# The chain's matmul groups stand at half-slots from a table in place of a formula

## The chip, the cores and the metric

The kernel runs on the 8 cores of one Trainium2 chip. Cores 2b and 2b+1 share batch b: each computes half of its 1024 rows (every second row of a pair, so that causal work is even) and repeats what both need. There are no exchanges between cores. The metric is the device time of the slowest core in microseconds.

## The reference

```python
x: (4, 1024, 1024);  xn = layernorm(x)
# attention: 32 heads of 32, 8 key/value heads, rope, causal
s = softmax(rope(xn @ wq.T) @ rope(xn @ wk.T).T / sqrt(32) + mask) @ (xn @ wv.T) @ wo.T
# "chain": one vector per batch, from the last row alone
thought = layer_norm(xn)[:, -1, :] @ agg_w + agg_b
for _ in range(4):
    t = gelu(layer_norm(thought) @ d1_w + d1_b)        # 1024 -> 4096
    thought = thought + (t @ d2_w + d2_b)              # 4096 -> 1024
broadcast = thought @ bc_w + bc_b
out = layer_norm(xn + sigmoid(xn @ gate_w + gate_b) * broadcast)
return x + s * silu(out)
```

## The kernel before

Two programs are woven into one instruction order. The **main work** is a list of 244 slots (`SLOTS`): transposes of 8 tiles of x (`x`), products for keys, queries, values and gate (`k`, `q`, `v`, `g`), 160 score slots (`s`, 8 head groups g of 20 units, each with scores, exponential, probability times values; the row maxima of group g+1 are made beside it), three `tail` slots, the output products (`o`, four column chunks of four row tiles; `o7` adds the last head group to the first chunk), and `end`.

The **chain** is the recurrent vector work: 164 groups in strict order (`GROUPS`). A `burst` is one block of 1 MB of chain weights, 8 matmuls of 512 columns against a vector (`chain`, L1183); there are 136. A `sel` (L1198) turns a finished sum into columns, `mean` and `var` (L1189) are the two partition sums of a layer norm, `norm` has no matmul, `bc` (L1202) spreads the result over the partitions. Between them small steps run on DVE, ACT (copy of the sum, L758, and gelu) and POOL (the power, L635).

Weights come through a **ring** of 4 places of 1 MB (`RING`): the load of ring block n+4 is issued by SP when burst n has used its place (L528, `ring_used`). The last 5 blocks of d2 are loaded once into **kept** places (`KEPT`), straight after the ring load before them, and reused in the later steps; the first burst on a kept place waits until all five have landed. One queue, SP's, issues all loads and stores in program order: main weights (`raw`), query and key scratch, chain blocks.

Slots of kinds k, q, v, g, s, o have two **half-slots**: a group can stand between the halves of the slot's product (after the scores in an `s` slot) or behind the slot; `x`, `tail` and `o7` have the one behind. That makes 448 half-slots, numbered 0 to 447 below. All engines walk the same lists in order, so PE waits at a group whose data isn't there, and everything behind it on PE waits as well. The formula `place_chain` walks over the half-slots with fixed estimates of slot, load and latency times, and puts a group at the first half-slot by which it reckons it ready.

Some of the end hangs on where `bc` stands (`_bc`, its slot): the rows of x are loaded again one slot behind it (`AGAIN_AT`), the last chunk of output weights is prepared at the later of `_bc`+1 and (o,1,2) (`PREP`, W_O+3: ACT high part L748, DVE low part L895), and the final norms of the four row tiles start at the later of `_bc`+1 and (o,1,1) (`Z_AT`, every second slot; DVE L1058 to L1065, POOL L639 and L653). Within a slot DVE does PREP, then Z.

## Time and profile before

| | |
|---|---|
| median of 2 runs | 662.77 us (662.35 to 663.19) |
| the profiled execution | 657.74 us |
| its span (slowest core, core 1) | 655.9 us |
| spans of the cores | 636.8 to 655.9 us |
| PE busy | 541.8 us, 83% |
| DVE, POOL, ACT busy | 308.7, 221.7, 187.3 us |
| DMA moved | 171.9 MB, 262 GB/s over the span |

A busy PE is not PE at its peak: the clock granted to it is 1.2 or 2.4 GHz, and the mean granted clock of core 1 was 0.897 of full. The DMA share is that of the core's 16 DMA engines. The chain that ended last has PE in 51% of the span and DMA in 26%, most of it loads of chain weights.

### The profile page before, as it was taken

How to read it: one execution, taken by the hardware profiler on the slowest of the kernel's cores; microseconds unless marked ns; L12 is line 12 of the kernel's file. 1: busy time of each engine (PE TensorE's matmuls, PEld its weight loads, DVE VectorE, ACT ScalarE, POOL GpSimd, SP SyncE). 2: the span in 40 equal slices, each digit the busy share in tenths (PEclk: the TensorE clock that was granted, in tenths of full speed). 3: DMA queues.
4: the chain of work that ended last, by engine and by line, in shares of the span. 5: the costliest groups of instructions: out<-in, count | busy, mean ns of one | idle time of the engine just before them, and what ended most of it. 6: DMA issues, size and time to landing. Idle time of an engine off the chain costs nothing.

```text
span 655.9 us, 8946 instructions; the slowest of 8 cores (636.8 to 655.9 us)
## 1 busy us (share of the span) xinstructions
PE 541.8 (83%) x3501; PEld 297.1 (45%) x3501; DVE 308.7 (47%) x594; ACT 187.3 (29%) x305; POOL 221.7 (34%) x150
## 2 busy tenths in 40 slices
PE   3599977978759999959998999996979896797970
PEld 2466533635537776713342333323323321266970
DVE  5753323222101434305656577557365603428997
ACT  4451110312102100012332446432334542343320
POOL 4402210111000000012716486846256563913354
PEclk9699999899869999966979999996879798888995
DMA  8989999999999599997747999992899669844203
GB/s 249 305 278 278 307 323 295 323 334 311 322 268 294 201 317 331 311 292 251 274 120 272 304 360 266 329 312 109 250 322 329 263 213 321 320 150 184 65 1 128
DMA packets 30025, 171.91 MB, mean 262 GB/s; under 512 B 4128, under 2 KB 5024, under 8 KB 11808
## 3 DMA queue, kind: packets, MB, share of 16 engines
q1 hardware_dynamic: 29728, 171.28, 80.9%
q8 instruction: 28, 0.46, 0.3%
q10 hardware_dynamic: 256, 0.07, 0.0%
q14 instruction: 13, 0.11, 0.0%
HBM read 162.87 MB, written 8.39 MB: 261 GB/s over the span
## 4 chain that ended last, share of the span: by engine, by line
PE 51%; DMA 26%; DVE 11%; issue 5%; POOL 3%; ACT 1%; SPq 0%; DVEq 0%; POOLq 0%; ACTq 0%
DMA ring<-in_chain_w 17%; PE cp L1183 17%; PE pb L1083 14%; PE pa L1097 7%; PE pb L1141 5%; DMA kept<-in_chain_w 5%; PE pb L1108 4%; DMA raw<-in_main_w 3%; DMA kept<-in_x 2%; DVE junk L925 2%; DVE mxa L932 1%; POOL rstd L639 1%; PE pb L1122 1%; DVE hl_o L895 1%; PE tp L1198 1%
## 5 line engine op out<-in xcount | busy, mean ns | idle before, releaser
L819 ACT ACTIVATE pr<-pb 128x512 f32<-128x512 f32 (+1 forms) x160 | 86.1, 555 | 151.8 <-PE pb L1141 81.5
L628 POOL TENSOR_TENSOR acc<-acc,pr 128x1536 f32<-128x1536 f32 (+5 forms) x48 | 102.4, 2132 | 22.2 <-ACT pr L819 18.2
L925 DVE CUSTOM_DVE_ANT_0 junk<-pa,mask_q 128x256 bf16<-128x256 f32 (+1 forms) x128 | 66.7, 555 | 62.5 <-PE pa L1097 56.5
L1183 PE MATMUL cp<-ring,t_pad 128*4 128x512 f32 (+1 forms) x576 | 79.0, 642 | 15.2 <-DMA ring<-in_chain_w 12.3
L1083 PEld LDWEIGHTS pb<-hl,xt 128*128 128x128 f32 x576 | 73.5, 197 | 24.3 <-issue 20.5
L1097 PE MATMUL pa<-ks,qs 96*128 96x512 f32 (+1 forms) x192 | 74.9, 444 | 10.5 <-DVE mxa L925 5.4
L1083 PE MATMUL pb<-hl,xt 128*128 128x256 f32 x576 | 79.2, 293 | 2.7 <-DVE rt L911 1.7
L1083 PE MATMUL pb<-xt,hl 128*128 128x512 f32 x288 | 79.1, 423 | 2.6 <-DVE xt L889 2.6
L1141 PE MATMUL pb<-qs,ks 97*128 97x512 f32 (+1 forms) x160 | 71.0, 455 | 4.1 <-issue 4.1
L1083 PEld LDWEIGHTS pb<-xt,hl 128*128 128x128 f32 x288 | 55.3, 201 | 33.6 <-issue 21.9
L895 DVE TENSOR_TENSOR hl<-raw,hl 128x2048 fp32r<-128x2048 f32 x9 | 22.8, 2528 | 90.4 <-ACT hl L748 90.2
L1183 PE MATMUL cp<-ring,h_in 128*1 128x512 f32 x352 | 50.9, 663 | 15.2 <-DMA ring<-in_chain_w 15.2
L1097 PEld LDWEIGHTS pa<-ks,qs 96*128 96x128 f32 x192 | 35.5, 208 | 56.3 <-DVE mxa L925 21.5
L923 DVE TENSOR_REDUCE mxa<-pa 128x1 f32<-128x512 f32 x64 | 42.7, 689 | 31.9 <-PE pa L1097 30.6
L1141 PEld LDWEIGHTS pb<-qs,ks 97*128 97x128 f32 x160 | 33.1, 211 | 50.9 <-issue 31.3
L1083 PE MATMUL pb<-hl_o,yt 128*128 128x256 f32 x384 | 48.9, 290 | 3.5 <-POOL yt L650 3.5
L1083 PEld LDWEIGHTS pb<-hl_o,yt 128*128 128x128 f32 x384 | 47.8, 197 | 5.9 <-POOL yt L650 3.8
L1108 PE MATMUL pb<-pr,v_sb 128*32 128x64 f32 (+7 forms) x512 | 49.0, 458 | 0.9 <-ACT rinv L834 0.9
L1042 DVE RECIPROCAL rinv<-rinv 128x128 f32<-128x128 f32 x32 | 28.1, 919 | 20.2 <-ACT rinv L834 20.2
L683 POOL TENSOR_TENSOR r<-rt,r 128x1024 fp32r<-128x1024 f32 x4 | 9.5, 2373 | 77.4 <-ACT r L800 77.4
L624 POOL TENSOR_TENSOR acc<-pr 128x1792 f32<-128x1792 f32 x8 | 32.0, 3997 | 0.0
L1183 PEld LDWEIGHTS cp<-ring,t_pad 128*4 128x4 f32 (+1 forms) x576 | 9.8, 87 | 44.3 <-issue 26.4
(118 smaller groups left out, 487.3 us busy)
## 6 DMA issues: line engine op xcount, KB each, us to landing
ring<-in_chain_w SPq DMA_DIRECT2D x116, 1024.0 KB, 11.5
raw<-in_main_w SPq DMA_DIRECT2D x10, 1024.0 KB, 10.7
qs<-q_scratch SPq DMA_DIRECT2D x24, 256.0 KB, 10.2
kept<-in_chain_w SPq DMA_DIRECT2D x5, 1024.0 KB, 24.8
kept<-in_x SPq DMA_DIRECT2D x8, 512.0 KB, 6.7
q_scratch<-r SPq DMA_DIRECT2D x8, 512.0 KB, 15.5
raw_o<-in_main_w SPq DMA_DIRECT2D x4, 1024.0 KB, 8.9
k_scratch<-r SPq DMA_DIRECT2D x4, 512.0 KB, 13.1
```

The costliest lines, as they stand in the source:

```text
L624: nc.gpsimd.tensor_tensor(acc[:, :, SUB:OWN], piece(0)[:, :, SUB:OWN], piece(1), ALU.add).then_inc(add_done, 1)
L628: nc.gpsimd.tensor_tensor(acc[:, :, SUB * j:OWN], acc[:, :, SUB * j:OWN], piece(j), ALU.add).then_inc(add_done, 1)
L819: nc.scalar.activation(piece(j)[:, :, c0:c0 + w], st[n % len(st)][:, 0:REP * w] .rearrange("p (h t) -> p h t", h=REP), ACT.Exp, scale=SCAL ...
L895: nc.vector.tensor_tensor(two, raw_of(w), f32(one), ALU.subtract).then_inc(w2_done, 1)
L923: last = nc.vector.tensor_reduce(top, at_, AX.X, ALU.max)
L925: last = nc.vector.tensor_tensor_reduce(out=junk[:, k % 2, n * w:(n + 1) * w], in0=at_, in1=mask_q[:, 512 - w:512], scale=1.0, scalar=3 * ...
L1042: nc.vector.reciprocal(part, part).then_inc(rv_done, 1)
L1083: last = nc.tensor.matmul(bank, lhs[a](k), rhs[c](k), start=(k, a, c) == (0, 0, 0), stop=(k, a, c) == (KT - 1, 1, 0))
L1097: last = nc.tensor.matmul(pa[k % 2][:, m * w:(m + 1) * w], qs[g % 3][0:QR, h, i * P:(i + 1) * P], ks[g % 3][0:QR, k0:k0 + w], start=True, ...
L1108: last = nc.tensor.matmul(yp[h * HD:(h + 1) * HD, q0:OWN], v_sb[:, j, g * HD:(g + 1) * HD], p[:, h, :], start=(j == 0), stop=(j == NJ - 1))
L1141: last = nc.tensor.matmul(bank, ks[g % 3][:, j * P:(j + 1) * P], qs[g % 3][:, :, q0:q0 + w], start=True, stop=not diag)
L1183: last = nc.tensor.matmul(cp[r:r + rows, :], lhs(kh * PARTS + part), place[:, kh, nb * 512:(nb + 1) * 512], start=start, stop=stop)
```

## The change

The formula is replaced by a table of 164 half-slot numbers, one for each group. The groups, their order, the ring of 4 and the 5 kept blocks are the same, and so is the main work. With `bc` in another slot, the entries that hang on it move too.

```diff
@@ -167,77 +167,28 @@
-SLOT_US = {"x": 3.2, "k": 3.0, "q": 2.9, "v": 2.5, "g": 2.7, "s": 0.92, "tail": 0.3, "o": 2.6, "o7": 1.3}
...
 HALVED = ("k", "q", "v", "g", "s", "o")
+HALF_SLOTS = [(s, half) for s, slot in enumerate(SLOTS[:CHAIN_SLOTS]) for half in range(2) if half or slot[0] in HALVED]
+PLACES = [
+    0, 1, 4, 4, 4, 4, 5, 6, 6, 8, 8, 8, 8, 8, 11, 11, 11, 13, 14, 14, 23, 23, 25, 25,
+    29, 29, 32, 36, 37, 38, 38, 38, 45, 45, 45, 55, 55, 55, 58, 59, 60, 63, 71, 71, 71, 71, 71, 72,
+    72, 72, 72, 76, 78, 78, 78, 82, 85, 87, 88, 88, 91, 93, 93, 94, 95, 96, 96, 98, 105, 110, 112, 113,
+    116, 124, 126, 129, 134, 134, 135, 135, 135, 135, 135, 135, 138, 139, 142, 142, 146, 148, 148, 156, 156, 165, 165, 168,
+    168, 192, 192, 194, 202, 206, 206, 206, 209, 214, 220, 226, 238, 238, 242, 248, 256, 256, 256, 256, 256, 256, 256, 256,
+    256, 259, 262, 264, 264, 268, 276, 276, 278, 281, 281, 294, 296, 298, 308, 316, 319, 334, 334, 334, 334, 336, 358, 360,
+    366, 368, 392, 392, 392, 414, 414, 414, 414, 414, 414, 414, 414, 414, 416, 422, 425, 430, 430, 441,
+]
...
 def place_chain():
     chain = [([], []) for _ in SLOTS]
-    now, last, last_burst, taken, landed = START_US, 0.0, -1.0, [], {}
...
-    assert not todo, len(todo)
-    return chain, now
-
-
-CHAIN, END_US = place_chain()
+    for group, place in zip(GROUPS, PLACES, strict=True):
+        s, half = HALF_SLOTS[place]
+        chain[s][half].extend(group)
+    return chain
+
+
+CHAIN = place_chain()
```

The same numbers for the formula's placement, as far as they matter below (s,g,u is the score slot of group g, unit u):

| groups | before | after |
|---|---|---|
| bursts 0 to 3 | 12, 12, 13, 16 | 5, 6, 6, 8 (k and x slots) |
| sel, mean, var, norm after burst 3 | 18 to 21 | 8 (all) |
| bursts 4 to 9 | 22, 22, 22, 23, 25, 27 | 11, 11, 11, 13, 14, 14 |
| bursts 10 to 19, sel, burst 20 | 28 to 43, 45, 48 | 23 to 38, 38, 38 |
| bursts 24, 25, 26 | 52, 53, 55 | 55, 55, 55 (end of the last q slot) |
| bursts 27 to 30 | 57, 59, 61, 62 | 58, 59, 60, 63 (v slots) |
| bursts 31 to 35 (kept) | 64, 66, 68, 70, 72 | 71 (all; end of the last v slot) |
| sel, mean, var, norm | 74 to 77 | 72 (all; inside (g,0,0)) |
| bursts 36 to 39 | 78 (all; inside (g,0,3)) | 76, 78, 78, 78 |
| bursts 52 to 55 | 103, 103, 104, 108 | 105, 110, 112, 113 ((s,0,0) is 104, 105) |
| step 2 layer norm: last burst, next burst | 141, 159 | 135, 146 |
| step 3: last burst, next burst | 279, 297 | 256, 268 |
| bursts 91 to 99 | 264, 270, 274, 279 (six) | 256 (all nine) |
| bursts 116 to 119 | 375, 375, 375, 380 | 358, 360, 366, 368 |
| bursts 120 to 122 | 385, 390, 395 | 392 (all; (s,7,4)) |
| bursts 123 to 131 | 400, 404, 409, 414 (six) | 414 (all nine; (s,7,15)) |
| sel, bursts 132 to 135 | 420, 423, 423, 423, 425 | 416, 422, 425, 430, 430 |
| `bc` | 433, slot (o,0,3) | 441, slot (o,1,2) |
| stretches of 5.5 score slots or more without a burst | four, 33 slots in all | nine, 78.5 slots in all |
| `AGAIN_AT`; PREP of W_O+3; `Z_AT` | (o7); (o,1,2); (o,1,1), then every second slot | (o,1,3); (o,1,3); (o,1,3), then every second slot |

## Rows read from the trace of the kernel before

**Rows 1.** Span and mean granted clock of the slowest core

```profile
core 1: 655.9 us, clock 0.897
```

**Rows 2.** Page, part 1: busy us, share of the span, instructions

```profile
PE 541.8 (83%) x3501; PEld 297.1 (45%) x3501; DVE 308.7 (47%) x594; ACT 187.3 (29%) x305; POOL 221.7 (34%) x150
```

**Rows 3.** Core 1 by stretches: length, each engine busy, granted clock, DMA share

```profile
24.00:154.30 130.30, 110.89 (x560) 65.84 (x560) 46.68 (x74) 25.41 (x31) 19.68 (x20) 0.93 0.99 308
40.00:44.00 4.00, 4.00 (x36) 1.90 (x38) 1.29 (x2) 1.11 (x3) 0.00 (x0) 1.00 0.49 156
154.30:190.00 35.70, 21.18 (x148) 14.85 (x148) 5.62 (x6) 5.78 (x10) 2.39 (x1) 0.80 1.00 305
222.90:285.30 62.40, 57.67 (x450) 42.56 (x446) 22.90 (x57) 6.21 (x6) 1.89 (x2) 1.00 1.00 320
```

**Rows 4.** Timeline of the SP queue, its one issue: start, us, what

```profile
203.56 1.12 SPq L482 DMA_DIRECT2D ks<-k_scratch  x2
```

**Rows 5.** Chain that ended last, the kept blocks: start, us, what

```profile
157.22 30.93 DMA kept<-in_chain_w
```

**Rows 6.** Timeline of PE from 172 to 224 us, idle before in brackets

```profile
188.19 1.89 PE L1183 MATMUL cp<-kept,h_in 128*1 128x512 f32 x8 [10.87 <-DMA kept<-in_chain_w]
...
199.33 3.13 PE L1083 MATMUL pb<-hl,xt 128*128 128x256 f32 x24
...
219.32 3.62 PE L1183 MATMUL cp<-ring,t_pad 128*4 128x512 f32 x32
```

**Rows 7.** Page, part 6: issues, size and median us to landing

```profile
qs<-q_scratch SPq DMA_DIRECT2D x24, 256.0 KB, 10.2
```

**Rows 8.** Timeline of all engines from 268 to 300 us

```profile
279.14 0.27 PE L1283 MATMUL tp<-ident,mxa 128*16 128x128 f32 x1
...
281.67 2.25 SPq L482 DMA_DIRECT2D ks<-k_scratch  x4
...
285.29 0.77 PE L1141 MATMUL pb<-qs,ks 97*128 97x512 f32 x1 [4.06 <-issue]
...
294.09 1.19 PE L1097 MATMUL pa<-ks,qs 96*128 96x256 f32 x4 [3.01 <-issue]
```

**Rows 9.** Stretches of the scores stage, columns as in rows 3

```profile
329.90:344.90 15.00, 14.80 (x77) 7.05 (x77) 9.10 (x29) 6.09 (x12) 3.08 (x4) 0.71 0.33 81
354.70:394.60 39.90, 38.05 (x272) 14.44 (x271) 26.83 (x68) 17.34 (x34) 28.73 (x15) 1.00 1.01 340
396.20:403.00 6.80, 6.19 (x41) 3.57 (x40) 4.81 (x14) 5.74 (x10) 3.07 (x3) 1.00 1.03 259
441.20:458.60 17.40, 12.44 (x60) 6.58 (x60) 12.45 (x27) 6.03 (x12) 9.99 (x6) 0.72 0.34 141
```

**Rows 10.** Timeline of PE from 440 to 468 us

```profile
448.06 0.35 PE L1189 MATMUL tp<-lsum,onesd 128*128 128x1 f32 x2 [2.82 <-DVE lsum L898]
```

**Rows 11.** Waits from 521 to 574 us: total, times, longest

```profile
PE cp L1183 <- DMA ring<-in_chain_w: 8.7, 4, 5.7
```

**Rows 12.** Timeline of PE from 532 to 576 us

```profile
558.39 1.89 PE L1183 MATMUL cp<-ring,h_in 128*1 128x512 f32 x8 [5.69 <-DMA ring<-in_chain_w]
...
573.99 2.74 PE L1183 MATMUL cp<-ring,t_pad 128*1 128x512 f32 x12 [2.88 <-DVE t_pad L989]
```

**Rows 13.** Timeline of all engines from 566 to 656 us, the end

```profile
597.94 37.73 PE L1083 MATMUL pb<-hl_o,yt 128*128 128x256 f32 x300 [3.55 <-POOL yt L650]
...
603.62 2.28 DVE L895 TENSOR_TENSOR hl_o<-raw_o,hl_o 128x2048 fp32r<-128x2048 f32 x1
...
605.82 1.21 DVE L1058 TENSOR_TENSOR gate<-gate,bcast 128x1024 f32<-128x1024 f32 x1
605.93 0.33 SPq L460 DMA_DIRECT2D raw_o<-in_main_w  x1
...
610.87 1.92 ACT L748 ACTIVATE hl_o<-raw_o 128x2048 fp32r<-128x2048 f32 x1 [3.57 <-DMA raw_o<-in_main_w]
...
615.14 2.28 DVE L895 TENSOR_TENSOR hl_o<-raw_o,hl_o 128x2048 fp32r<-128x2048 f32 x1
```

56 lines of the change are left out of this document (removed).

## The prediction

> **What bounds the kernel now.** I read the spans first [rows 1]: the slowest core is core 1 and its clock is high nearly all the time, so what is to be found is waiting. The page's first part [rows 2] says that PE is busy in 541.8 of 655.9 us and no other engine in half of them. The stretches [rows 3] then split the run. From 24 to 190 us the 16 DMA engines are busy at a share of 0.99 to 1.00: this stretch is bound by transfers, and PE stands 20 us (24 to 154) and 14.5 us (154 to 190) beside them. The only hole is at 40 to 44 us, at 0.49, 2.0 us lost. From 222.9 to 285.3 us, the gate products, PE is busy in 57.7 of 62.4 us. In the scores PE leads: a stretch where bursts lie evenly (354.7 to 394.6) has PE busy in 38.1 of 39.9 us at full clock, and the last stretch of the chain (521 to 574) again waits on transfers, 8.7 us in four waits [rows 11]. The end, from 597.9 us on, is a sequence on DVE [rows 13].
>
> **The early chain, half-slots 0 to 55: nothing, by transfers.** The table puts bursts 0 to 9 up to 13 half-slots earlier, where x and the first weights are only arriving. PE will stand there: burst 2 stands where its block has not landed, the first step's sel, mean and var stand in one half-slot, and I reckon that the main work falls some 12 us behind by half-slot 24 (about 80 us). But at half-slot 55 both placements have used bursts 0 to 26 and done the same main work, so the same bytes have passed, and the queue was never empty but for the 2.0 us at 40 us [rows 3]. Earlier use of the first four places fills that hole. I take 2 us forward for the landing of the kept blocks. PE has room for its delay: half-slots 24 to 55 are 31 x 1.55 us (half of the 3.13 of a product slot) and 15 bursts at 0.9 us (3.62 us for four) [rows 6], 62 us, so it could be there at 142 us, and was there at 154.3.
>
> **The kept blocks, half-slots 55 to 78: -10 us.** Five kept loads are issued when burst 26 is used, the same half-slot 55, and the last lands at 188.15 us (157.22 + 30.93 [rows 5]). PE waited 10.87 us for them at burst 31 [rows 6], with slots v4 to v7 still to do. The table puts all five bursts behind v7, so these four slots, 4 x 3.1 us [rows 6], run while the loads land. New sequence: landing at 188.2 - 2 = 186; five bursts, the first at 1.9 us (low clock) and four at 1.0 [rows 6], 191.9; half a slot, 1.6; then sel, mean and var in one half-slot. No row has these three together; the bounds are 0 (all as spread out as now) and 8.3 us (what the most delayed norm stretch has beyond its work, below [rows 9]). I take 3.5, nearest to sums of its small steps. Then the other 3 half-slots' worth and a half of the gate slots, 9.1 us, and bursts 36 to 39, 4 us: 210 us. What follows at once is the first maxima of group 0, and these need q and k from scratch. Their loads were issued at 203.56 us [rows 4] with 10.2 us to landing [rows 7], from 204.7 on that is 215, less 2 to 4 us because the q stores leave earlier. So PE goes on at about 212.5 instead of 222.9 (219.32 + 3.6 [rows 6]): -10, bounds -6 and -13. The gate products behind it are bound by PE, hold the same 16 bursts before the last slot's end, and shift along.
>
> **Into the scores: -1 us.** The first score waited 6.1 us from the turn of the maxima (279.14) to 285.29 [rows 8], which goes through ACT and a small DMA. Bursts 52 and 53 lay in that wait; now they stand behind it, +1.9. But SP no longer has to wait for them before it issues k of group 1 (281.67), whose late landing held PE for 3.01 us at 294.09 [rows 8]: it leaves 2.4 us earlier and with two blocks fewer ahead, -3. Sum -1, bounds -3 and +2.
>
> **The middle of the scores, half-slots 110 to 358: +8 us.** PE leads here, so taking the chain forward gains nothing by itself; the same bursts cost the same. What can change is how PE waits and its clock. Rows: the even stretch 354.7 to 394.6 has 28 slots and 12 bursts in 39.9 us, so 1.0 us a slot with bursts taken off at 1.0. The stretch 329.9 to 344.9 with no burst and a norm in it took 15.0 us for 8.5 slots at a mean granted clock of 0.71, 6.5 us over; 441.2 to 458.6 took 17.4 for 9 slots at 0.72, 8.3 over [rows 9], of which 2.82 is one wait for `mean` [rows 10]. The table gives the two norms less room (5.5 and 6 slots from burst to burst where there were 9), sel to mean half a slot: I add 1.5 us each, +3, bounds 0 and +8. It also leaves longer stretches without bursts, nine instead of four. In such a stretch PE has only main work, and DVE, busy 26.8 us of 39.9 in the even stretch [rows 9], has near as much to do as PE, so that small waits appear where a burst covered them. I price one more stretch lost to the low clock, +5; bounds -2 and +25. Against this price stands a page: the Trainium skill, "TensorE: Matmul & The Clock Gate", section "A second HAM failure mode: psum-queue depth-cycling", says that frequent micro-idles of PE between groups of matmuls make its clock swing between the two levels. The low clock in both burst-free stretches agrees; by that rule every long stretch would be lost, the rival below; with no such effect the sum would be 5 us less.
>
> **The last step, half-slots 358 to 422: -11 and -2 us.** Old bursts 120 to 122 and 125 waited for their loads, the last of them queued behind main weights and two tiles of x: 8.7 us [rows 11], 5.69 of it before burst 125 at low clock after [rows 12]. In the table bursts 116 to 119 come 11 to 17 half-slots earlier, so loads of 120 to 123 are issued during (6,7) to (6,12) and have landed before half-slot 392. Bursts 123 to 131 stand together at (7,15); the loads of 124 to 126 are issued at (7,4), behind W_O+1 and x (2 MB). At 320 GB/s [rows 3] a block is 3.3 us, so these five take 16.5 us, and one load alone has 4.9 us to landing (605.93 to 610.87 [rows 13]); before burst 126 PE has 3 slots, 3 bursts, 11 slots and 3 bursts, about 20 us. I leave a wait of 1.5 us. Sum: -8.7 + 1.5, and -3.8 because bursts and scores after these waits ran at the low clock (1.89 us a burst for 0.9 [rows 6, 12]): -11, bounds -13 and -4. The sum of the last step then waited 2.88 us for DVE before burst 132 [rows 12], behind the low part of W_O; now sel stands ahead of that DVE work and two bursts less directly behind: -2, bounds -3 and +1.
>
> **The end: -0.5 us.** Bursts 133 to 135, in a row at low clock before, now stand among the output slots. Two of them lay before the last values (2.74 us for one and a half [rows 12]): the values are done 3.4 us sooner. With `bc` out of slot (o,0,3) DVE and PE no longer do it ahead of the x statistics, and the wait of 3.55 us before `o7` (597.94 [rows 13]) goes: the low part of W_O+2 (603.62) moves 4 us towards the values. Against it: PREP of W_O+3 now stands in the same slot as the first norm and DVE does it first. Its load is issued when the part before is finished (605.93), ACT takes it at 610.87 for 1.9 us, DVE 2.3 us more [rows 13]. So the first norm starts about 9.3 us behind the end of the part of W_O+2 instead of at once (605.82), while the 2.3 us that stood between first and second norm (615.14) are spared: net +7 - 4 = +2.9. With -3.4: -0.5, bounds -4 and +8. `bc` itself, ready some 5.5 us behind the end of that part, is covered by this wait; without it it would cost 3 us. The load of x again stands behind W_O+3 and is needed 15 us later: nothing.
>
> **Sum.** -10 - 1 + 8 - 11 - 2 - 0.5 = -16.5 us. The profiled execution took 657.74 us, 1.9 more than its span; it becomes 641.2. The median of the runs is 662.77, 1.0076 times as much, so 646 us.
>
> **The rivals.** (a) *All the waits go and nothing comes in their place*: the clock holds, middle -2 instead of +8: 657.74 - 26.5 = 631.2, 636 us. For it: 396.2 to 403, six slots without bursts, had full clock and took 6.8 us [rows 9]; against: the two stretches at 0.71 and 0.72. (b) *The gain is given back in the middle*: three stretches lost at 6.5 us: 641.2 + 14.5 = 655.7, so 661 us, or 654 with two. (c) *Slower*: one mechanism, the clock in burst-free stretches. There are five more of them, at 6.5 to 8.3 us each 32 to 42 us, against 24.5 us of gains: +8 to +17, so 671 to 680 us. It decides from the fourth stretch lost. By the page named above this is what would happen. For it: those same two stretches; against: PE's idle time in them is mostly at the norms, and the new long stretches mostly have none. (d) *The transfers don't follow*: the early half-slots leave the queue empty, and the kept blocks land as late as before or later: the -10 becomes 0, 656 us. Against: by count of bytes, at every half-slot up to 55 one load at least is waiting.
>
> **Chances.** Forecast (640 to 651) 0.45; (a) 0.17; (b) and (d), 652 to 661, 0.28; (c) 0.10. The range that holds 8 in 10 reaches over (a) and most of (b): 633 to 661. A measurement here can tell 2% (13.3 us) from no change, so faster means under 649.5: three quarters of the forecast, all of (a) and little else, 0.56; slower means over 676, part of (c), 0.05; the rest 0.39.
>
> **What would show it.** No wait over 4 us for kept blocks behind v7; maxima of group 0 near 212 us; first score near 275; no waits for ring loads of over 2 us from (6,12) on; burst 123 to 131 in one row; the first norm about 9 us behind DVE's part of W_O+2. It is wrong if the kept blocks land after 190, if the granted clock in half-slots 168 to 192 and 319 to 358 falls to the low level, or if the norm steps idle PE for over 5 us each.

## The result and the profile after

The changed kernel takes 631.0 us (median; 623.2 to 644.0), the kernel before 662.6 us beside it. The ratio is **0.948 [0.945, 0.952]**, 34 us by 662.6: faster than the 646 forecast, and 2 us below the low end of the range. In some executions, the profiled one of the changed kernel among them (cores 4 and 5, from 128 to 288 us), cores of a die ran at a lowered granted clock for a while; the medians of the times take these executions in and the ratios leave them out.

The spans of cores 1 and 5 of the changed kernel, the slowest being core 5 (answers to [rows 1]), and core 1 over its whole span, as PE, PEld, DVE, ACT, POOL busy (answers to [rows 2]):

```profile
core 1: 612.9 us, clock 0.930
...
core 5: 630.7 us, clock 0.887
```

```profile
0.00:612.90 612.90, 517.93 (x3501) 296.13 (x3501) 302.32 (x594) 186.19 (x305) 222.59 (x150) 0.93 0.85 280
```

The same 3501 matmuls keep core 1's PE busy for 517.9 us where it was 541.8, and its idle time falls from 114.1 to 95.0 us: the change removes both waiting and matmuls at the low clock. I read rows on core 1 and, where numbers are compared, medians over the eight cores:

| up to | before | after | what this interval adds to the difference |
|---|---|---|---|
| burst 26 ends | 152.2 | 151.4 | -0.8 |
| first maxima | 221.8 | 214.2 | -6.8 |
| first score | 280.4 | 275.4 | +2.6 |
| score (0,12) | 310.9 | 296.4 | -9.5, with one burst more |
| score (6,12) | 515.3 | 498.8 | -2.0, with four more |
| last values | 570.4 | 537.9 | -16.0, with five fewer |
| first norm, its second DVE step | 598.4 | 574.0 | +8.1 |
| end | 647.2 | 620.3 | -2.5 |

The column adds up to -27 us and not to the 34 of the ratio. Over the six cores other than 4 and 5 the end moves from 647.3 to 617.3 us, -30; where the rest arises the profiles don't tell.

Places first, PE's rows of the changed kernel on core 1, idle before them in brackets:

```profile
176.25 4.47 PE L1134 MATMUL cp<-kept,h_in 128*1 128x512 f32 x40
183.88 0.35 PE L1140 MATMUL tp<-lsum,onesd 128*128 128x1 f32 x2 [0.75 <-DVE lsum L849]
...
204.31 0.74 PE L1048 MATMUL pa<-ks,qs 96*128 96x256 f32 x4 [2.21 <-DMA qs<-q_scratch]
...
268.95 0.76 PE L1092 MATMUL pb<-qs,ks 97*128 97x512 f32 x1 [5.24 <-DMA qs<-mt]
```

The wait of 10.87 us for the kept blocks [rows 6] is gone: the five bursts (x40) start without one, 4.47 us in a row (on other cores with at most 1.1 us). The first norm step costs two waits of 0.75 us, the second at 184.98. The first maxima wait 2.21 us for q, the gate that the prediction named. The first score waits 5.24 us, bare of bursts now (4.06 us behind two bursts before [rows 8]).

The stretches between the same scores, first before, then after: length, PE, PEld, DVE, ACT, POOL busy (instructions), granted clock, DMA share, GB/s. The borders are scores (0,0), (0,12), then (1,12), (4,0), (5,9) and (6,12); 331.1 to 368.5 is a part of (1,12) to (4,0):

```profile
285.30:314.70 29.40, 25.38 (x102) 8.49 (x102) 10.51 (x31) 6.63 (x12) 6.36 (x3) 0.66 0.82 263
...
354.30:424.00 69.70, 66.22 (x471) 25.52 (x469) 47.18 (x116) 33.16 (x62) 49.84 (x26) 1.00 1.00 321
424.00:482.80 58.80, 50.19 (x331) 18.76 (x329) 35.72 (x77) 18.97 (x36) 27.43 (x16) 0.88 0.74 227
482.80:521.80 39.00, 34.94 (x211) 13.25 (x211) 24.06 (x49) 16.02 (x30) 20.89 (x12) 0.85 0.93 343
```

```profile
268.90:291.00 22.10, 21.76 (x109) 8.05 (x110) 10.24 (x31) 6.64 (x12) 6.70 (x3) 0.80 0.83 271
...
331.10:368.50 37.40, 33.47 (x243) 13.29 (x242) 23.75 (x63) 18.29 (x35) 25.54 (x14) 1.00 0.99 319
331.10:409.30 78.20, 71.17 (x529) 27.99 (x527) 46.45 (x121) 32.97 (x64) 52.14 (x27) 1.00 1.00 323
409.30:459.00 49.70, 42.51 (x280) 15.69 (x279) 32.90 (x73) 18.48 (x35) 25.20 (x15) 0.93 0.86 274
459.00:491.40 32.40, 31.28 (x202) 12.61 (x202) 20.36 (x50) 17.37 (x32) 20.53 (x11) 0.90 0.65 250
```

The scores (0,0) to (0,12) are done in less busy time and with less idle: 102 matmuls in 25.4 us at clock 0.66, 109 in 21.8 at 0.80. The stretch 331.1 to 368.5 holds the burst-free half-slots 168 to 192 that were to lose the clock, and has it at 1.00. The other stretch that the prediction named, half-slots 319 to 358, stood at the low level for 3.4 to 6.8 us of some 30 on each core, as in the kernel before (3.4 to 10.2 of 32 to 36). One stretch is slower: (1,12) to (4,0), where the table has 25 bursts and the formula 19, takes 3.5 us more once the bursts are taken off at 0.92 us each (medians 52.3 and 55.8), on core 1 at clock 1.00 and a DMA share of 1.00 in both; PE waits 3.9 us for ring loads there, and before it waited for none (medians). Over the whole run a core spent 112 us at the low level before and 90 after (medians).

PE's rows in the last step, and what sets the first norm, all of the changed kernel:

```profile
516.73 3.61 PE L1134 MATMUL cp<-ring,h_in 128*1 128x512 f32 x32
520.16 4.47 PE L1134 MATMUL cp<-kept,h_in 128*1 128x512 f32 x40
```

```profile
550.80 2.29 DVE L846 TENSOR_TENSOR hl_o<-raw_o,hl_o 128x2048 fp32r<-128x2048 f32 x1 [0.23 <-ACT hl_o L699]
558.09 0.69 DVE L948 TENSOR_TENSOR bcast<-tp,bcast 128x512 f32<-128x512 f32 x1 [4.99 <-PE tp L1153]
...
560.83 4.53 DVE L846 TENSOR_TENSOR hl_o<-raw_o,hl_o 128x2048 fp32r<-128x2048 f32 x1
565.29 1.21 DVE L1009 TENSOR_TENSOR gate<-gate,bcast 128x1024 f32<-128x1024 f32 x1
```

Bursts 123 to 131 stand in one row (x32 and x40) without a wait (at most 1.4 us for a load on other cores), where the last step had 8.7 us of waits for loads, 5.69 of it before burst 125 [rows 11, 12]. At the end the first norm (565.29) comes 12.2 us behind the part of W_O+2 (553.1): `bcast` and the part of W_O+3 stand ahead of it, as reckoned, 3 us later than reckoned.

### The profile page after: what moved, and what is told of

The parts are those of the page before. It is cut to its first block, busy times and chain, and to the rows that moved or that the text cites. A ratio compares the mean times of both kernels' runs of the same rounds, so it can differ in the third digit from the quotient of the medians.

```text
span 630.7 us, 8945 instructions; the slowest of 8 cores (610.3 to 630.7 us)
## 1 busy us (share of the span) xinstructions
PE 538.5 (85%) x3501; PEld 309.8 (49%) x3501; DVE 302.0 (48%) x594; ACT 185.9 (29%) x305; POOL 222.3 (35%) x150
## 4 chain that ended last, share of the span: by engine, by line
PE 44%; DMA 25%; DVE 11%; POOL 8%; issue 5%; ACT 4%; SPq 2%; DVEq 0%; ACTq 0%; POOLq 0%
PE pb L1034 13%; PE cp L1134 13%; DMA ring<-in_chain_w 13%; PE pa L1048 6%; DMA q_scratch<-r 6%; PE pb L1092 4%; POOL acc L579 4%; PE pb L1059 3%; DMA qs<-q_scratch 2%; DMA kept<-in_x 2%; DMA qs<-mt 1%; SPq L491 1%; DVE mxa L883 1%; PE pb L1073 1%; POOL rstd L590 1%
## 5 line engine op out<-in xcount | busy, mean ns | idle before, releaser
L770 ACT ACTIVATE pr<-pb 128x512 f32<-128x512 f32 (+1 forms) x160 | 84.4, 555 | 114.8 <-PE pb L1092 69.6
L579 POOL TENSOR_TENSOR acc<-acc,pr 128x1536 f32<-128x1536 f32 (+5 forms) x48 | 102.9, 2144 | 25.4 <-ACT pr L770 21.7
L1034 PEld LDWEIGHTS pb<-hl,xt 128*128 128x128 f32 x576 | 83.1, 229 | 18.2 <-issue 16.9
L1034 PE MATMUL pb<-hl,xt 128*128 128x256 f32 x576 | 87.2, 317 | 0.0
L1048 PE MATMUL pa<-ks,qs 96*128 96x512 f32 (+1 forms) x192 | 71.1, 429 | 5.8 <-DVE mxa L876 2.3
L1034 PEld LDWEIGHTS pb<-xt,hl 128*128 128x128 f32 x288 | 60.3, 214 | 30.6 <-issue 12.3
L1092 PE MATMUL pb<-qs,ks 97*128 97x512 f32 (+1 forms) x160 | 64.4, 424 | 4.3 <-DMA qs<-mt 4.3
L1134 PE MATMUL cp<-ring,h_in 128*1 128x512 f32 x352 | 48.2, 642 | 6.9 <-DMA ring<-in_chain_w 6.1
L1059 PE MATMUL pb<-pr,v_sb 128*32 128x64 f32 (+7 forms) x512 | 46.5, 440 | 2.0 <-ACT pr L770 1.5
L1092 PEld LDWEIGHTS pb<-qs,ks 97*128 97x128 f32 x160 | 31.5, 202 | 27.3 <-issue 19.5
L862 DVE TENSOR_TENSOR rt<-pb,cs 128x512 f32<-128x512 f32 x24 | 14.9, 682 | 37.7 <-PE pb L1034 37.7
L1134 PEld LDWEIGHTS cp<-ring,t_pad 128*4 128x4 f32 (+1 forms) x576 | 10.2, 86 | 45.5 <-issue 25.3
```

The lines of the kernel that those rows point to most:

```text
L579: nc.gpsimd.tensor_tensor(acc[:, :, SUB * j:OWN], acc[:, :, SUB * j:OWN], piece(j), ALU.add).then_inc(add_done, 1)
L770: nc.scalar.activation(piece(j)[:, :, c0:c0 + w], st[n % len(st)][:, 0:REP * w] .rearrange("p (h t) -> p h t", h=REP), ACT.Exp, scale=SCAL ...
L1034: last = nc.tensor.matmul(bank, lhs[a](k), rhs[c](k), start=(k, a, c) == (0, 0, 0), stop=(k, a, c) == (KT - 1, 1, 0))
L1048: last = nc.tensor.matmul(pa[k % 2][:, m * w:(m + 1) * w], qs[g % 3][0:QR, h, i * P:(i + 1) * P], ks[g % 3][0:QR, k0:k0 + w], start=True, ...
L1059: last = nc.tensor.matmul(yp[h * HD:(h + 1) * HD, q0:OWN], v_sb[:, j, g * HD:(g + 1) * HD], p[:, h, :], start=(j == 0), stop=(j == NJ - 1))
L1092: last = nc.tensor.matmul(bank, ks[g % 3][:, j * P:(j + 1) * P], qs[g % 3][:, :, q0:q0 + w], start=True, stop=not diag)
```

## The experiments

Times are ratios to the kernel before, measured beside it; the changed kernel was not measured again beside them, so a comparison with it goes through two ratios. In the diffs `old` is the formula's placement written as a table and `new` the changed kernel's. "Net" is a stretch's length less 0.92 us for each burst in it, and milestones and stretches are medians over the cores of the profiled execution.

### The change in four steps

```diff
-PLACES = old
+PLACES = old[:42] + new[42:51] + old[51:]
```

> The kernel before with one part of the change: bursts 31 to 35 behind v7 (half-slot 71), their sel, mean and var at 72, all else at the old places. By the prediction's term the load time of the kept blocks is covered by v4 to v7, 10 us less than before (0.985 of before, 652 to 653 us). Rival (d), the transfers decide and the gate stage waits for q and k from scratch anyway: 0 to -4 us (0.994 to 1.000). The trace of the changed kernel shows the first maxima 8 us earlier in the median of the cores, so I lean to -8.

Only bursts 31 to 35 and their norm step are moved. Measured: 0.992 [0.988, 0.996], -5 us. The bursts end 4.5 us behind the landing (20.4 before), the first maxima start at 218.0 (221.8) and the first score at 279.6 (280.4). Half of the gain is lost again on the way to the first maxima, as core 1 shows:

```profile
213.01 1.04 PE L1134 MATMUL cp<-ring,t_pad 128*4 128x512 f32 x8 [3.24 <-DMA ring<-in_chain_w]
...
217.68 1.22 PE L1048 MATMUL pa<-ks,qs 96*128 96x256 f32 x4 [0.95 <-DMA qs<-q_scratch]
```

PE comes earlier and waits for the ring load of burst 39 and for q: together 2.8 to 5.2 us on the eight cores, 4.6 in the median.

```diff
+PLACES = new[:55] + old[55:]
```

> The table's places up to burst 39, the old ones behind. It differs from k1_kept in bursts 0 to 30, up to 13 half-slots earlier. By the prediction these are worth 2 us or nothing, since transfers bound that stretch: same as k1_kept within 2 us. Rival: the earlier use keeps more loads in flight and the queue moves more per us (core 1 moved 335 GB/s against 308 and was at half-slot 55 13.7 us sooner): 5 to 10 us less than k1_kept.

Measured: 0.993 [0.988, 0.998]: with all early places moved too, the same as with the kept bursts alone. The early chain is worth nothing, as forecast.

```diff
+PLACES = new[:142] + old[142:]
```

> The table's places up to the sel behind burst 115, the old ones behind. Against k2_early it adds bursts 40 to 115, the middle of the scores. The prediction's term: +8 us (low clock in long stretches without bursts, norms with less room), less 1 us at the first scores. The slower rival: +20 and more. What the two traces suggest, after the fact: 12 to 16 us less, half of it at the first scores (k of group 1 issued before bursts 52 and 53, and less low clock behind), the rest because the clock is high in more of the stage.

Measured: 0.974 [0.968, 0.980]. From the entry into the scores up to the sum after burst 115 the table gives 1.9%, -12.5 us. I had +7 for this (-1 and +8). This is where the prediction fails most, and the experiments below look into it.

```diff
+PLACES = new[:158] + old[158:]
```

> The table's places up to burst 131, the old ones for the last sel, bursts 132 to 135 and bc. Against k3_mid it adds bursts 116 to 131. The prediction's term: -11 us (8.7 us of waits for ring loads and their low clock). Rival: the loads of bursts 124 to 126 come as late as before and the wait moves to the front of the block of nine: -3 us. Against the changed kernel it undoes the tail: the prediction has the tail at -2.5 us in all, the trace suggests that the tail costs 3 to 6 us, so k4_last would be 3 to 6 us faster than the changed kernel (0.943 of before).

Its four executions scatter from 626.9 to 645.9 us, so there is no ratio. In the profile (6,12) to the last values takes 45.7 us, against 56.6 with the kernel above, of which three more bursts already done ahead are 2.8: about -8 us for the last step. From (6,12) to the end it takes 122.5 us, the changed kernel 121.5: the values come 6.6 us sooner there and the rest takes 5.6 longer. So the places of the tail are worth about -1 us (forecast -2.5).

### The end

```diff
-    366, 368, 392, 392, 392, 414, ..., 425, 430, 430, 441,
+    366, 368, 392, 392, 392, 414, ..., 425, 430, 430, 437,
```

> The changed kernel with bc at half-slot 437, slot (o,1,0), in place of 441: the first norm goes back to slot (o,1,1), ahead of DVE's low part of W_O+3. The prediction has that order at +7 us for the first norm and 2.3 spared behind it; from the last values to the first norm the traces have 28 us before and 36 after. If DVE's order is the cause: 4 to 6 us less than the changed kernel (0.940). Rival: the first output product gates everything, no difference (0.948).

`bc` goes to (o,1,0), so that the first norm stands ahead of the part of W_O+3. Measured: 0.945 [0.942, 0.948] (changed kernel 0.948 [0.945, 0.952]). DVE's rows:

```profile
557.90 2.29 DVE L846 TENSOR_TENSOR hl_o<-raw_o,hl_o 128x2048 fp32r<-128x2048 f32 x1 [0.25 <-ACT hl_o L699]
...
562.95 3.37 DVE L1009 TENSOR_TENSOR gate<-gate,bcast 128x1024 f32<-128x1024 f32 x1 [0.25 <-DVE bcast L948]
```

The norm starts 2.8 us behind the part of W_O+2 (560.2), not 12.2, and the values to first norm take 30.0 us, not 36.9. But the part of W_O+3 now stands between the first two norms (8.1 us becomes 10.3). From the last values to the end the profiles have 3 us less, which the two ratios don't tell from nothing: the order in which DVE works was rightly read, its price is small.

### The entry into the scores

```diff
-    72, 72, 72, 76, ..., 94, 95, 96, 96, 98, 105, 110, 112, 113,
+    72, 72, 72, 76, ..., 94, 95, 96, 96, 98, 103, 103, 112, 113,
```

> The changed kernel with bursts 52 and 53 back at half-slot 103, in the wait before the first score. By the prediction: -1.9 us for filled waiting, +3 us for k of group 1 issued behind them, so 1 us slower than the changed kernel. By the traces (22.1 us from first score to (0,12) with 7 bursts against 29.4 with 6, clock 0.80 against 0.66) the late landing also costs low clock: 4 to 8 us slower (0.957). If the size comes from elsewhere in the stretch: no difference.

Bursts 52 and 53 are put back into the wait before the first score, in the changed kernel. Measured: 0.959 [0.952, 0.967], +7 us (± 6) on the changed kernel. PE's row on core 1 and the stretch (0,0) to (0,12):

```profile
272.68 0.55 PE L1048 MATMUL pa<-ks,qs 96*128 96x256 f32 x1 [9.17 <-issue]
```

```profile
262.40:290.60 28.20, 18.54 (x93) 7.27 (x94) 10.32 (x31) 6.52 (x12) 6.70 (x3) 0.76 0.80 245
```

The first score is earlier, but k of group 1 is not there: 9.17 us on this core, 5.6 to 9.2 over the eight. (0,0) to (0,12) goes from net 14.1 back to 22.5 us, its time at the low clock from 4.6 to 13.7.

The same from the other side, in the kernel before: the bursts stay in the wait, and only SP's turn is changed.

```diff
+                if slot == ("g", D // CW - 1, NQ - 1):
+                    sp.wait_ge(g_done, 4 * NQ)
+                    load_k(1)
-                    if g == 0:
-                        sp.wait_ge(g_done, 4 * NQ)
-                        load_k(1)
-                    else:
+                    if g:
```

> The kernel before with the load of k of group 1 issued by SP in slot (g,3,3), ahead of the loads that wait for bursts 52 and 53, instead of in (s,0,0); no group moves. The prediction has the late landing at 3 us. By k7_b52 (7 us) it costs that with the low clock behind it: 3 to 6 us less than before (0.993). If the bursts' place and not the order of the loads was the cause: no difference (1.000).

Measured: 0.991 [0.988, 0.994], -6 us, with every chain group where it was. SP's first issue of k, and the stretch from the first score to (0,12):

```profile
278.22 1.06 SPq L482 DMA_DIRECT2D ks<-k_scratch  x2
```

```profile
283.10:305.00 21.90, 19.68 (x101) 6.76 (x102) 10.34 (x31) 6.63 (x12) 6.29 (x3) 0.92 1.02 345
```

k leaves at 278.2, not 281.7 [rows 8]; the wait of 3.01 us for it is gone, and so is most of the low clock around it: the same twelve scores take 21.9 us at 0.92, not 29.4 at 0.66. But the 3.01 us are core 1's, the shortest of the eight waits: on the others PE waited 3.5 to 7.2 us for k in the kernel before, 5.7 in the median of all. In the median, too, the stretch is 7.5 us shorter, 4.7 us of it idle time of PE and 2.8 busy time, with 3.7 us at the low level instead of 13.7. This is about half of what the stretch up to (6,12) gains.

### The burst-free stretches

```diff
-    ..., 142, 146, 148, 148, 156, 156, 165, 165, 168, 168, 192, 192, 194, 202, 206, 206, 206, ...
+    ..., 142, 146, 150, 154, 158, 162, 166, 170, 174, 178, 182, 186, 190, 194, 198, 202, 206, ...
```

> The changed kernel with bursts 68 to 83, 84 to 99 and 100 to 115 spread evenly between the same first and last half-slots of each step (4, 2.8 and 4.4 half-slots apart). By the slower rival, where stretches without bursts lose the clock, this is faster by 5 us or more. By the traces (331 to 394 us of the changed kernel, with a stretch of 12 slots without a burst, has clock 1.00) the clock is the same and the time within 2 us; if the table's places are fitted to when loads land and when PE waits, even places are 3 to 6 us slower.

Bursts 68 to 115 stand evenly. Measured: 0.967 [0.959, 0.975], slower than the changed kernel by 2%. It waits for loads in (2,0) to (4,0), which takes 77.1 us and not 67.7; on core 1 this one and another of 4.71 us at 372.43:

```profile
409.18 1.88 PE L1134 MATMUL cp<-ring,h_in 128*1 128x512 f32 x7 [5.50 <-DMA ring<-in_chain_w]
```

An even spread makes PE wait for loads that the table's gaps give time to land, 8.8 us of such waits in (2,0) to (4,0) for 3.7 (medians), and on this core each of the two long ones is followed by a burst at the low clock (here seven matmuls in 1.88 us).

```diff
-    ..., 142, 146, 148, 148, 156, 156, 165, 165, 168, 168, 192, 192, 194, ...
+    ..., 142, 146, 146, 146, 146, 166, 166, 166, 166, 186, 186, 186, 186, ...
```

> The changed kernel with the same 48 bursts in twelve blocks of four, 7 to 11 score slots without a burst between them. By the slower rival (each long stretch without bursts costs 6.5 to 8.3 us of low clock) 30 us and more slower than the changed kernel. If only waits of PE bring the clock down: each block finds its four loads landed, so within 3 us of the changed kernel, but with the queue idle between blocks.

Blocks of four, 7 to 11 slots without a burst between them. Measured: 0.970 [0.964, 0.977]. The loss is in (1,12) to (4,0), net 65.0 us against 55.8, and it is made of waits for loads, of which this is one of seven on core 1:

```profile
373.86 1.89 PE L1134 MATMUL cp<-ring,t_pad 128*4 128x512 f32 x8 [1.41 <-DMA ring<-in_chain_w]
```

PE waits 8.5 us for ring loads in this stretch, 3.9 in the changed kernel (medians). It is at the low level there for 7.2 us where the changed kernel has none, and each time this starts within 5 us of the beginning of such a wait, or at the norm step at the stretch's end. So a block of four doesn't find its loads landed, as was expected of it, and it is the waits and not the gaps between the blocks that bring the low clock.

```diff
-    ..., 135, 135, 138, 139, 142, 142, 146, ..., 256, 259, 262, 264, 264, 268, ...
+    ..., 135, 135, 141, 144, 147, 150, 153, ..., 256, 262, 265, 268, 271, 274, ...
```

> The changed kernel with the room of the kernel before around the norms of steps 2 and 3: last burst to next burst 9 score slots instead of 5.5 and 6, mean, var and norm three half-slots apart. The prediction priced the less room at +3 us, so this would be 3 us faster than the changed kernel. By the traces the stretch without bursts around a norm is where the kernel before idled and had its low clock (0.71 and 0.72); if the length of that stretch is the cause, this is 3 to 8 us slower. If neither, the same (0.948).

The norm steps of steps 2 and 3 get 9 slots of room, bursts 68 to 71 and 100, 101 follow. Measured: 0.956 [0.949, 0.962], no better than the changed kernel. By stretches it is not so plain: (4,0) to (4,16), behind the second of the two norm steps, is 2.7 us shorter, 3.4 us at the low level for 6.8, and (0,12) to (1,12) is 1.9 us longer, with 3.1 us of waits for ring loads for 0.8. So the price of less room is refuted for the two norms together, not for each.

### The turns of the maxima

In the last group of maxima before (6,12), the kernel before (DVE's joining of the two halves, L932, POOL's long addition, PE's transpose of the maxima):

```profile
512.87 3.97 POOL L624 TENSOR_TENSOR acc<-pr 128x1792 f32<-128x1792 f32 x1
512.88 3.99 DVE L932 TENSOR_TENSOR mxa<-mxa 128x8 f32<-128x8 f32 x1
...
516.92 0.28 PE L1283 MATMUL tp<-ident,mxa 128*16 128x128 f32 x1 [2.58 <-DVE mxa L932]
```

and the same place after:

```profile
485.86 0.17 DVE L883 TENSOR_TENSOR mxa<-mxa 128x8 f32<-128x8 f32 x1
...
486.25 4.01 POOL L575 TENSOR_TENSOR acc<-pr 128x1792 f32<-128x1792 f32 x1
...
488.44 0.28 PE L1234 MATMUL tp<-ident,mxa 128*16 128x128 f32 x1
```

The join of 8 elements a partition takes 0.17 us when it starts ahead of POOL's addition, and 3.99, the whole of it, when it starts 0.01 us behind. The eight joins take 0.17, 1.82, 2.82, 0.17, 2.26, 0.17, 3.98, 3.99 us before and 0.17, 2.49, 2.54, 0.17, 0.53, 3.63, 3.99, 0.17 after, the same on every core within 0.3 us: the change moves the last one ahead of its addition (and the sixth behind one). The Trainium skill, "SBUF — State Buffer", section "Who interferes with whom", says that a DVE instruction with two SBUF inputs contends with a POOL one that reads SBUF, and that whichever issues first keeps the other out; the two rows at 512.87 agree, 3.97 against 3.99 us. Three kernels try it.

```diff
-    ..., 320, 325, 329, 335, 340, 345, 351, 355, 360, 366, ...
+    ..., 320, 325, 329, 335, 340, 345, 347, 349, 350, 366, ...
```

> The kernel before with bursts 112 to 115 at half-slots 345, 347, 349 and 350 instead of 345, 351, 355 and 360, so that no burst stands between (6,3) and (6,12), as in the table. The changed kernel spends 7.6 us there after bursts are taken off, the kernel before 12.7. If the shift of PE against POOL's addition makes the join of the maxima escape it: 4 to 5 us less than before (0.993), and the join of group 7 takes 0.17 instead of 3.99 us. If the gain there needs the rest of the table: no difference, or slower by the waits for the loads of the closer bursts.

The kernel before, with bursts 112 to 115 at 345, 347, 349 and 350. Measured: 0.989 [0.981, 0.997], beside a kernel before that scattered more than elsewhere (661.5 to 692.7 us), so the place is read rather than the ratio.

```profile
515.04 0.17 DVE L883 TENSOR_TENSOR mxa<-mxa 128x8 f32<-128x8 f32 x1
...
515.74 0.27 PE L1234 MATMUL tp<-ident,mxa 128*16 128x128 f32 x1
```

Three bursts moved ahead of the join are enough: 0.17 us and no wait, net of (6,4) to (6,12) 12.7 to 8.2 us (7.6 in the changed kernel).

```diff
-                    nc.vector.tensor_tensor(mxa[:, 0, :, 2:4], mxa[:, 0, :, 2:4], mxa[:, 1, :, 2:4], ALU.max
-                                            ).then_inc(mx_ready, 1)
+                    nc.vector.tensor_reduce(mxr[:, :, 2:4], mxa[:, :, :, 2:4].rearrange("p a h i -> p h i a"),
+                                            AX.X, ALU.max).then_inc(mx_ready, 1)
```

> The kernel before with one DVE operation changed in form: the two partial row maxima of a group are joined by a reduce with one SBUF input into a tile of its own, not by a maximum of two SBUF inputs. In the trace of before this operation of 0.17 us takes 1.8 to 3.99 us for five of the eight groups, each time it starts beside a large addition on POOL, and PE then waits up to 2.58 us at the turn with low clock behind it. If DVE stands behind POOL because of the two inputs: 5 to 10 us less than before (0.989). If it stands whatever the form: 1.000, and the reduce shows the same lengths.

The kernel before, with the join as a reduction of one SBUF input. Measured: 0.988 [0.979, 0.998], beside the same scattered kernel before; its 657.1 us by the 662.6 of the other comparisons would be 0.992. The groups of instructions at that line, before and here (busy, mean ns), and the place that answers to the rows above:

```profile
L932 DVE TENSOR_TENSOR mxa<-mxa 128x8 f32<-128x8 f32 x8 | 15.4, 1922 | 0.3
```

```profile
L933 DVE TENSOR_REDUCE mxr<-mxa 128x8 f32<-128x16 f32 x8 | 1.4, 173 | 0.3
```

```profile
502.97 0.17 DVE L933 TENSOR_REDUCE mxr<-mxa 128x8 f32<-128x16 f32 x1
...
502.97 4.02 POOL L625 TENSOR_TENSOR acc<-pr 128x1792 f32<-128x1792 f32 x1
...
504.36 0.28 PE L1284 MATMUL tp<-ident,mxr 128*16 128x128 f32 x1
```

It starts at the same moment as POOL's addition and takes 0.17 us. All eight joins do, 15.4 us of DVE become 1.4, and (4,16) to (5,9) and (6,4) to (6,12) are 2.5 and 4.8 us shorter.

```diff
-    366, 368, ..., 414, 414, 416, 422, 425, 430, 430, 441,
+    366, 368, ..., 414, 414, 416, 422, 425, 430, 430, 437,
-                    nc.vector.tensor_tensor(mxa[:, 0, :, 2:4], ...
+                    nc.vector.tensor_reduce(mxr[:, :, 2:4], ...
```

> The same change of form in k5_bc (the changed kernel with bc at 437). Its turns still wait 2.7 us in (4,8) and (5,8). If the form is the cause: 4 to 7 us less than k5_bc (0.937). If not: 0.945.

The changed kernel with both finds, `bc` at (o,1,0) and the reduction. Measured: **0.930 [0.917, 0.943]** (621.7 us, 616.7 to 627.5), the fastest kernel of the study. The kernel before had a median of 669.5 us beside it; by the 662.6 of the other comparisons the ratio would be 0.938. (4,0) to (6,12) takes 76.1 us, 81.9 in the changed kernel.

### The norm step between (4,0) and (5,9)

What (4,16) to (5,9) gains (5.5 us net) isn't a join: the seventh takes 4 us in both kernels. But the norm step before it meets POOL too. The kernel before, core 1 (PE's wait behind the second row is the 2.82 us of [rows 10], the one behind the fourth 2.15 us, then four bursts take 5.54 us):

```profile
444.26 3.43 POOL L628 TENSOR_TENSOR acc<-acc,pr 128x1536 f32<-128x1536 f32 x1 [2.90 <-ACT pr L819]
...
444.42 3.30 DVE L987 TENSOR_TENSOR th<-th,vec 128x8 f32<-128x8 f32 x1
...
453.79 5.38 POOL L628 TENSOR_TENSOR acc<-acc,pr 128x1280 f32<-128x1280 f32 x2
453.89 2.81 DVE L959 TENSOR_TENSOR cen<-cen,vec 128x8 f32<-128x8 f32 x1
```

and the changed kernel, where the step stands 26 half-slots earlier and POOL's additions there are short (768 elements and less):

```profile
405.99 1.81 POOL L579 TENSOR_TENSOR acc<-acc,pr 128x768 f32<-128x768 f32 x1 [4.90 <-ACT pr L770]
...
407.30 0.53 DVE L938 TENSOR_TENSOR th<-th,vec 128x8 f32<-128x8 f32 x1
```

Its wait for the mean is 0.16 us. Two kernels move single groups of this step in the kernel before.

```diff
-    279, 285, 288, 291, 294, 297, 297, 297, 297, 306, ...
+    279, 284, 288, 290, 294, 297, 297, 297, 297, 306, ...
```

> The kernel before, with the sum (sel) of the norm step after burst 99 at half-slot 284 instead of 285, and its var at 290 instead of 291; nothing else moves. In the kernel before, DVE's addition of 8 elements with two SBUF inputs (L987) starts 0.16 us behind a POOL addition of 3.43 us and takes 3.30 us, PE waits 2.82 us for the mean behind it; L959 starts 0.10 us behind another POOL addition and takes 2.81 us, PE waits 2.15 us for maxima behind it, and four bursts follow at the low clock (5.54 us for 3.6). Theory A (the norm step is slow because its small steps stand behind POOL's additions): half a slot earlier they start ahead of them; L987 and L959 take 0.2 to 0.6 us, both waits of PE go below 1 us, (4,0) to (5,9) takes 52 to 56 us (59.6 before, medians), ratio 0.988 to 0.994. Theory B (the norm step's room and the missing bursts make it slow, or the clock falls there whatever waits): the small steps may be short but the stretch stays at 58 us or more, ratio 0.998 to 1.002. It would say nothing if the additions move along and the small steps stay long.

Measured: 1.002 [0.998, 1.005]. The addition of 8 elements was still 0.17 us behind POOL's and took 3.29. But at the end of the norm step two steps now stand behind additions, where there was one, and PE's wait grows from 2.15 to 3.91 us, (4,16) to (5,9) from 28.3 to 29.8:

```profile
448.71 2.59 DVE L909 TENSOR_SCALAR cen<-cen,lrs 128x8 f32<-128x8 f32 x1
...
451.54 2.25 DVE L911 TENSOR_TENSOR t_pad<-cen,vec 128x8 f32<-128x8 f32 x1
...
454.75 0.79 PE L1048 MATMUL pa<-ks,qs 96*128 96x512 f32 x1 [3.91 <-DVE mxa L876]
```

```diff
-    279, 285, 288, 291, 294, 297, 297, 297, 297, 306, ...
+    279, 282, 288, 291, 294, 297, 297, 297, 297, 306, ...
```

> The kernel before, with one entry changed: the sum (sel) of the norm step after burst 99 stands at half-slot 282 instead of 285. Half a slot earlier had not been enough: DVE's addition (L938 there, L987 before) still began 0.17 us behind POOL's and took 3.29 us. One and a half slots earlier it should begin about 1 us ahead of POOL's addition. Theory A (DVE's two-input step behind POOL's addition makes the wait): it takes 0.17 us, PE's wait for the mean falls from 2.82 to under 0.5 us, (4,0) to (4,16) is 2 to 3 us shorter (31.3 us before, median), ratio 0.994 to 0.998. Theory B (the wait comes from the room between sum and mean, or PE waits elsewhere for as long): the wait for the mean may go, but (4,0) to (4,16) keeps 31 us, ratio 0.999 to 1.001.

Measured: 0.998 [0.994, 1.001].

```profile
447.03 0.17 DVE L938 TENSOR_TENSOR th<-th,vec 128x8 f32<-128x8 f32 x1
...
450.35 2.76 DVE L921 TENSOR_TENSOR sq<-cen 128x8 f32<-128x8 f32 x1
...
453.44 0.56 PE L1140 MATMUL tp<-lsum,onesd 128*128 128x1 f32 x2 [2.58 <-DVE lsum L849]
```

The addition is free, 0.17 us, and no wait for the mean is left; but without it the square, two steps on, comes behind the same POOL addition, takes 2.76 us, and PE waits 2.58 us for the variance. The wait was handed on, one stretch is 1.0 us shorter, and the whole is not told from no change. So theory A's mechanism is in the rows, and its price in the ratio is not.

### Attempts that gave nothing

```diff
-    336, 358, 360, 366, 368, 392, ...
+    336, 366, 366, 366, 368, 392, ...
```

> The changed kernel with bursts 116 and 117 at half-slot 366, behind the turn of the maxima in (6,8), where the table has them just ahead of it (358, 360). The trace of before has a wait of 2.58 us at this turn and low clock for 10.2 us behind it, the changed kernel neither. If the two bursts cover it: the wait returns, 2 us and 3 to 5 us of low clock, 4 to 6 us slower. If DVE is late by its own work whatever PE does: no difference beyond 1 us.

Bursts 116 and 117 moved behind the last turn, to see whether it was they that covered it: 0.957 [0.951, 0.962], (6,4) to (6,12) net 7.4 us, its join at 0.17. They covered nothing there; the join's moment decides. The kernel is 6 us slower than the changed one all the same (± 4), 2.5 of them from (6,12) to the last values; the rest lies in stretches whose places are the same.

```diff
-    268, 276, 276, 278, 281, 281, ..., 319, 334, 334, 334, 334, 336, ..., 430, 430, 441,
+    268, 276, 276, 278, 280, 281, ..., 319, 320, 320, 334, 334, 336, ..., 430, 430, 437,
```

> The changed kernel with bc at 437 (as k5_bc), burst 104 at 280, ahead of the turn in (4,8), and bursts 112 and 113 at 320, ahead of the turn in (5,8). The changed kernel still waits 2.7 us at each of these turns, with 3.4 and 6.8 us of low clock. If bursts cover them: 4 to 8 us less than k5_bc (0.935). If their loads come too late for the new places: no gain.

Single bursts shifted into the waits at the turns in (4,8) and (5,8), with `bc` at (o,1,0): 0.948 [0.942, 0.954]. The joins stay as long (3.65 and 3.99 us). (4,0) to (4,16) gains 2.5 us net with 3.4 us at the low level for 6.8, so here a burst does cover a wait; but the neighbouring stretches give it back.

```diff
-    96, 96, 98, 105, 110, 112, 113,
+    96, 96, 98, 103, 103, 112, 113,
+                if slot == ("g", D // CW - 1, NQ - 1):
+                    sp.wait_ge(g_done, 4 * NQ)
+                    load_k(1)
```

> k15_both with bursts 52 and 53 in the wait ahead of the first score (103) and SP's load of k of group 1 ahead of the loads that wait for them. If the wait of 5 to 6 us can be filled without making k late: 2 us less than k15_both. If the order of loads behind (rings 51 and 52 later) costs as much: same.

On top of the fastest, bursts in the wait and k early: 0.943 [0.930, 0.955], from four executions between 615.3 and 630.8 us that scatter too much to tell it from that kernel.

## Why the prediction was wrong

In the terms of the sum, by the differences of ratios above, times 662 us:

| step of the prediction | forecast | measured |
|---|---|---|
| early chain | 0 | 0 (0.992 and 0.993) |
| kept blocks | -10 | -5 [-8, -3] |
| into the scores | -1 | -6 (0.991), -7 by the reverse |
| middle of the scores | +8 | -6 (what is left of -12.5 ± 5) |
| last step, end | -11 -2 -0.5 | -17 ± 5 by ratios; -8 and -1 by stretches |
| sum | -16.5 | -34 |

**Early chain: right**, with its reason: burst 26 ends at 151.4 us and before at 152.2, the kept blocks land 0.8 us earlier.

**Kept blocks: the mechanism right, the size half.** v4 to v7 cover the landing, at most 1.1 us of wait is left in the changed kernel, and q's landing gates the maxima, 2.21 us. The first maxima came at 214.2 for 212.5 forecast. But the sum took its gain from core 1 and left out what else must have landed: with this step alone PE waits 4.6 us in the median for the ring load of burst 39 and for q, and the first maxima are 3.8 us earlier. It also took the gate stretch to be bound by PE and to shift along unchanged, though its own row has a DMA share of 1.00 there [rows 3]; that stretch grew from 58.6 to 61.2 us. At the first score 5 us were left. That the first score came at 275.4 for "near 275" is luck: 275 was reckoned from core 1's 285.3, and the median core started from 280.4.

**Into the scores: the step failed in size, twice.** The prediction saw the late k of group 1 and priced it by the 3.01 us of core 1, where the median core waited 5.7. And it priced only the wait. The scores around it ran at the low clock, and that went with it: 13.7 us at the low level became 3.7 with SP's turn alone, 2.8 us of busy time. It had even priced this for the last step (-3.8 for low clock behind waits) and left it out here.

**The middle: the step failed in sign, +8 forecast and -6 measured.** Both its terms stood on the belief that the two stretches at 0.71 and 0.72 [rows 9] were slow because no burst stood in them. The second of them was slow with waits behind small DVE steps in it: the wait of 2.82 us for `mean` was in the rows [rows 10], priced as room; what ran beside DVE then wasn't looked at. The first had no such wait: no DVE step of 8 elements took over 0.23 us there and PE waited nowhere over 0.2 us on core 1, and yet the clock was low for 10.2 us:

```profile
336.20:346.40 10.20, 10.03 (x37) 3.56 (x40) 6.41 (x20) 2.80 (x6) 3.85 (x3) 0.50 0.03 8
```

Cores 2, 4 and 7 went through the same slots between (0,12) and (1,12) with at most 0.3 us at the low level. So missing bursts alone don't bring the low clock there, nor does a small step; its cause stays open, and the change doesn't remove it (6.8 us at the low level between (0,12) and (1,12) in the median, before and after). Nothing measured supports the price on burst-free stretches: the twelve slots without a burst kept clock 1.00, blocks of four lost time by loads, and so did even spreading.

What the change does remove is one join of 3.99 us before (6,12), 5 us net in that stretch (one move of three bursts shows it alone), and 5.5 us net in (4,16) to (5,9), where the time at the low clock falls from 8.2 to 0.2 us. The latter follows the norm step ahead of it, whose small DVE steps stand behind POOL's long additions before and beside short ones after. That they set PE's waits is shown from two sides; that the 5.5 us are theirs isn't, since no kernel took all of these waits away alone, and it stays open.

Against that stand 3.5 us net that the change costs in (1,12) to (4,0): the prediction took the same bursts to cost the same wherever they stand, and 25 of them in that stretch wait 3.9 us for their loads. The Trainium skill, "TensorE: Matmul & The Clock Gate", section "A second HAM failure mode: psum-queue depth-cycling", says that frequent short idle times of PE between groups of matmuls make its clock swing between the levels. By that rule every long stretch would have been lost; the trace doesn't bear it out here, 1.00 from half-slot 168 to 192 and no more low clock than before from 319 to 358.

**Last step and end: right in order, the size not settled.** No wait for a load over 2 us from (6,12) on, nine bursts in a row, DVE's work of W_O+3 ahead of the first norm. The two ways to measure it, -9 us by stretches and -17 ± 5 by ratios, don't agree, and 8 us of the 34 hang on that. The norm was 12.2 us behind instead of 9.3, 2.2 of it because that DVE step took 4.53 us beside POOL's product.

**The rivals.** (a), all waits gone and nothing in their place at 636 us, was nearest, and too high still. (b) and (c) fell with the clock: 22 us less at the low level, not more. (d) fell as it was put, since the kept blocks land 0.8 us earlier in the median; but the loads behind them took back half of the gain.

Of the 17.5 us by which the sum missed, the middle has 14, the entry into the scores 5 and the end 3.5, and the kept blocks' 5 went the other way.

## What to carry to other kernels

When an instruction of 8 elements takes 4 us now and 0.17 at another time, look at what runs beside it at its start before explaining the gap that it leaves: here a sum over groups (mean 1922 ns) hid eight values between 0.17 and 3.99. A wait that hangs on such a step is handed to the next one when only the first is moved (2.82 us for the mean became 2.58 for the variance); change the form of the step, or put the whole run of them beside short work. A wait costs more than its own length when the clock falls with it: 7.5 us went with k's wait, 4.7 idle and 2.8 of slow matmuls; price both, and read a wait on all cores before pricing it, since the slowest core's 3.01 us was the shortest of eight. Work moved forward is free only while its loads land in time: where the DMA share is 1.00, more bursts in a stretch bring waits. And a stretch that is slow and lacks something (bursts, room) isn't slow for lack of it until a kernel that gives it back says so; here the other cores, at full clock in the same slots, already said it.

## What the runs showed of the hardware

A DVE instruction with two SBUF inputs that starts just behind a POOL instruction takes as long as that one does: 3.99 us beside 3.97, for a step of 0.17. The large one at the end shows it in the same way, 4.53 us for 2.29 beside POOL's 2.39 us:

```profile
560.82 2.39 POOL L604 TENSOR_TENSOR gate<-gate,bcast 128x1024 f32<-128x1024 f32 x1 [11.10 <-DVEq L950]
```

So did a TENSOR_SCALAR of 8 elements with one tensor input, 2.59 us at 448.71 beside POOL's addition. A reduction with one SBUF input was untouched, 0.17 us at the very start of a 4.02 us addition. The Trainium skill says both, in the section named above: `tensor_scalar` can enter a mode that takes the shared ports, `tensor_reduce` never contends.

TensorE kept the full clock through 37.4 us with PE busy in 33.5 of them and half of its slots without a burst. Around the waits for the first score (0.6 to 4.1 us) and for k (3.0 to 7.2 us) it stood at the low level for 13.7 of 29.6 us in the median, and for 3.7 of 22.1 when k was there. It also fell to the low level for 10.2 us on core 1 with no wait of PE over 0.4 us near it, on some cores and not on others with the same instructions.
